# All five blocks of engine programs opened with the option that leaves out GpSimd's drain at the block's end

## What was changed

The option `no_gpsimd_drain=True` is given where each block is opened. With it the drain instruction of GpSimd that closes a block is left out. The programs inside the blocks, their semaphores and the waits at the end of GpSimd's programs stay as they are, and so does the meeting of all engines at the block's end.

```diff
@@ setup @@
-                with nc.Block() as block:
+                with nc.Block(no_gpsimd_drain=True) as block:
```

## The computation

```python
def reference(x, router_w, router_b, wq, wk, wv, w_qkv, w_out, centroids, ln_g, ln_b, W1, b1, W2, b2):
    x = x + attn_a(layernorm(x), router_w, router_b, wq, wk, wv)
    x = x + ffn(layernorm(x), centroids, ln_g, ln_b, W1, b1, W2, b2)
    x = x + attn_b(layernorm(x), w_qkv, w_out)
    x = x + ffn(layernorm(x), centroids, ln_g, ln_b, W1, b1, W2, b2)
    return x                                  # x is (16, 512, 128) f32
# attn_a: the 128 highest-scored of a row's 512 tokens (rw = x . router_w + router_b)
#   finally take the mirrored token: output[b, i] = x[b, 511 - i]; all others are 0
#   (a first write of softmax attention at the same places is overwritten)
# ffn: each token goes to the one of 8 experts with the highest x . centroid;
#   y = x + relu(norm(x) @ W1[e] + b1[e]) @ W2[e] + b2[e], with F = 512
# attn_b: 16 heads of 8, rotary positions, softmax over 512 tokens, output projection
```

## Where the time went without the edit

| | before |
|---|---|
| median of three runs | 1517.57 us (1516.8 to 1518.55) |
| the profiled execution, its own time | 1516.53 us |
| its span | 1514.7 us |
| granted TensorE clock, mean | 0.886 of full speed |
| busy share | TensorE 79%, VectorE 74%, ScalarE 59%, GpSimd 43% |

### One profiled run, no edit

How to read it: one execution, slowest core, us unless ns; L and a number is a source line. 1 busy time by engine, 2 the same in 40 slices (tenths; PEclk the granted TensorE clock), 3 DMA queues, 4 the chain that set the end, 5 groups by cost and what they waited for, 6 DMA issues and landing times. The chain is left out here.

```text
span 1514.7 us, 32921 instructions
## 1 busy us (share of the span) xinstructions
PE 1195.3 (79%) x8239; PEld 616.6 (41%) x8240; DVE 1128.1 (74%) x3361; ACT 895.9 (59%) x2005; POOL 651.8 (43%) x766
## 2 busy tenths in 40 slices
PE   4145279992189899999989989989998988719997
PEld 4135279991022223233233323323322322219997
DVE  6898356654478998898898889889889886236664
ACT  4256245550004777777777777777777777705564
POOL 3227735551243145355435535635543522144554
PEclk8655589995557999999999999999999999959999
DMA  7022423320321332232233124233223310023332
GB/s 237 0 85 94 129 82 102 102 87 25 69 48 41 53 74 52 61 64 71 52 64 86 51 55 88 54 69 64 74 49 64 71 36 23 7 71 98 102 103 66
DMA packets 92186, 107.03 MB, mean 71 GB/s; under 512 B 12523, under 2 KB 77348, under 8 KB 92068
## 3 DMA queue, kind: packets, MB, share of 16 engines
q1 hardware_dynamic: 80064, 78.27, 22.9%
q0 software_dynamic: 10752, 26.30, 5.1%
q10 hardware_dynamic: 1252, 1.08, 0.3%
HBM read 61.74 MB, written 43.07 MB: 69 GB/s over the span
## 5 line engine op out<-in xcount | busy, mean ns | idle before, releaser
L1105 DVE TENSOR_REDUCE neg<-p_max 128x1 f32<-128x512 f32 x1024 | 677.8, 680 | 118.8 <-PE p_max L1341 118.2
L1248 ACT ACTIVATE prob<-p_s 128x512 f32<-128x512 f32 x1024 | 562.8, 599 | 241.4 <-PE p_s L1313 234.1
L1341 PE MATMUL p_max<-k_t,q_t 48*128 48x512 bf16 x1024 | 336.9, 398 | 68.1 <-DVE neg L1105 35.8
L1313 PE MATMUL p_s<-q_t,k_t 64*128 64x512 bf16 x1024 | 334.4, 385 | 29.1 <-ACT prob L1248 27.3
L1327 PE MATMUL p_o<-prob,val 128*32 128x512 f32 x2048 | 273.8, 606 | 10.5 <-ACT o_t L1254 9.5
L782 ACT ACTIVATE hid<-p_hid,pack 128x128 f32<-128x128 f32 x576 | 164.2, 368 | 177.8 <-PE p_hid L742 177.8
L1341 PEld LDWEIGHTS p_max<-k_t,q_t 48*128 48x128 bf16 x1024 | 72.2, 94 | 393.3 <-DVE neg L1105 336.7
L751 PE MATMUL p_res<-w_sb,hid 128*128 x1152 | 155.1, 278 | 1.3 <-DVE res L709 1.1
L742 PE MATMUL p_hid<-xn_t,w_blk 128*128 128x128 f32 x1152 | 155.3, 279 | 0.0
L697 DVE COPY w_blk<-w_sb 128x512 f32 x144 | 61.5, 427 | 120.9 <-PE p_hid L742 85.0
L742 PEld LDWEIGHTS p_hid<-xn_t,w_blk 128*128 128x128 f32 x1152 | 143.2, 195 | 0.2 <-issue 0.2
(11 more groups left out here) (228 smaller groups left out, 1533.2 us busy)
## 6 DMA issues: line engine op xcount, KB each, us to landing
x_blk<-sorted SPq DMA_DIRECT2D x144, 128.5 KB, 2.0
kept<-parts SPq DMA_DIRECT2D x32, 384.0 KB, 2.9
q_t<-kept SPq DMA_DIRECT2D x192, 64.0 KB
k_t<-kept SPq DMA_DIRECT2D x192, 64.0 KB
xb<-x SPq DMA_DIRECT2D x16, 256.0 KB, 3.8
xr<-x SPq DMA_DIRECT2D x16, 256.0 KB, 3.2
q_t<-neg_t SPq DMA_DIRECT2D x192, 4.0 KB
sorted<-pads SPq DMA_DIRECT2D x2, 1028.0 KB, 7.3
```

Source lines behind the costliest of these rows:

```text
L1105: dve.tensor_reduce(neg[:, j, 2 * g + a:2 * g + a + 1], max_bank(n)[:], AX.X, ALU.max, negate=True)\
L1248: act.activation(prob[s % 2][:, k, :], p_s[k % 2][:], ACT.Exp, scale=SCALE)\
L1313: pe.matmul(p_s[k % 2][:], k_t[b % 3][rows, h // 2, t * P:(t + 1) * P], q_t[b % 3][rows, h // 2, :], start=True, stop=True).then_inc(s_don ...
L1341: pe.matmul(max_bank(n)[:], q_t[b % 3][rows, g, j * P:(j + 1) * P], k_t[b % 3][rows, g, :], start=True, stop=True).then_inc(max_done, 1)
```

## Expected

No arithmetic engine was taken to bound the kernel where the change acts; block ends wait for GpSimd. The ends sum to 6.0 + 5.8 + 7.4 + 5.8 = 25 us, less a fifth about 20, so 1497 us, range 1490 to 1513.

## On the chip

Change in run time: -1.7%.

| | before | after |
|---|---|---|
| median of six runs beside each other | 1516.3 us (1514.87 to 1518.55) | 1491.06 us (1490.02 to 1492.62) |
| ratio to before, with its 95% interval | | 0.9833 (0.982 to 0.9845) |
| span of the profiled execution | 1514.7 us | 1488.3 us |

The kernel became 25.2 us faster. Each engine executes as many instructions as before. The first part of the page of the changed kernel: busy us, share of the span and number of instructions of each engine.

What follows compares the result with a forecast made beforehand.

Steps and rivals of the forecast that it cites:

- The step that priced the drain of an experts end: At each experts end, 8.6 us less 2.3 for DMA landing and 0.5 for the engines' meeting leaves about 5.8 us.
- The rival: At block ends, the 5.8 us are GpSimd's DMA semaphore wait or later sequencer code; kernel stays at 1517 us; chance 0.19.
- The deduction of a fifth: Off the 25 us for all ends, for GpSimd's own end waits, register work and branches, which stay: about 20 us.
- The upper bound: Gain at the ends of route, experts, attention and experts again: 6.0 + 5.8 + 7.4 + 5.8 = 25 us.
- Two terms of the bound: Route's end, 8.8 us less 2.3 and 0.5: 6.0; attention's end, 7.9 us left after pads move, less 0.5: 7.4.
- Setup's end gives nothing: Between setup and route: no gain, as GpSimd had no DMA out, was done early, and VectorE idles only 0.5 us.

## Afterwards

### Why the prediction was right

**The cause.** The main cause of the 25.2 us (1516.3 to 1491.06 us) is that GpSimd's drain takes about 5.9 us at the end of each block in which GpSimd has issued indirect DMAs. That time lay on the path in four blocks. The drain is no row of the trace; its time is the difference between an end with it and one without. From the start of GpSimd's last DMA to the next block or the end, the two experts ends went from 8.6 to 2.7 us, route's from 8.8 to 3.6 and attention's from 11.4 to 6.1. This makes 22.4 us of the 26.4 us by which the profiled span fell. With the drain back in the two experts blocks alone the kernel took 1505.02 us, and of the four ends just their two were long again, 8.6 and 8.9 us.

**The forecast was 1497 us, within 1490 to 1513.** The measured 1491.06 us lies near the fast edge of that range. It comes from two differences: the ends gave 22.4 us where 20 were forecast, and route became 3.7 us shorter inside, which no step of the forecast had. The second was luck.

**The step that priced the drain of an experts end held.** From the 8.6 us it took 2.3 us for the DMA's landing and 0.5 us for the meeting of the engines, read from setup's end where GpSimd had no DMA out, and gave the remaining 5.8 us to the drain. The experts ends became 6.0 and 5.9 us shorter. The rival was that the time is spent in the completion of the DMAs, with nothing left for the drain to do. It fell: with a memset behind GpSimd's last wait, that memset started 2.4 us after the last DMA's start, and after its 7 us there were still 6.3 us to the next block. The Trainium skill, *DMA: Bandwidth & Descriptors*, section *Anatomy of one DMA — SWDGE (gpsimd) path*, gives a DMA of this path a fixed cost of about 2.0 us, most of it the receipt of the write. The trace agrees in the size, with 2.3 us to landing and 2.4 us to GpSimd's next instruction; how much of that is the receipt, no run shows.

**The deduction of a fifth was wrong.** The upper bound of the gain was 25 us, and a fifth was taken off for waits, register work and branches of GpSimd's own, which made 20. A fifth of 5.8 us is 1.2 us, and the experts ends had nothing of that size in them. After the DMA's 2.4 us only 2.7 - 2.4 = 0.3 us remain in the changed kernel.

**Two terms of the bound were mis-sized the other way.** Route was put at 6.0 us and gave 5.2; attention was put at 7.4 and gave 5.3. After attention the DMA engines work until about 1337 us, 4 us after the last indirect issue of GpSimd, and the next block opens at 1339.2, about 2 us later. Without a drain these 2 us are still there, and of them the bound had set aside only the 0.5 us of the meeting. What fills the rest was not tried, nor why route's end keeps about a microsecond more than that of experts. The ends together gave 22.4 us, between the 20 forecast and the 25 of the bound.

**"Setup's end gives nothing" missed an effect.** At the end itself nothing was paid: VectorE was idle for 0.5 us with and without the drain, and for 0.52 us when GpSimd was made to reach its drain after VectorE's last instruction. But with setup's drain alone put back the kernel took 1497.57 us, and its trace has route 3.7 us longer. In the kernel before, three of route's 64 indirect DMA issues start 0.01 to 0.02 us after VectorE has begun a pair of adds, and take 2.1 us instead of 0.96. The timeline of the kernel before, and below it that of the changed kernel, where the issue starts 0.09 us ahead of the pair:

```profile
121.97 2.46 DVE L565 SCALAR_TENSOR_TENSOR tiles<-mirrored,chosen,tiles  x8 [0.61 <-issue]
122.27 0.96 POOL L638 DMA_INDIRECT sorted<-tiles,row_i  x1 [0.30 <-issue]
123.54 1.05 POOL L638 DMA_INDIRECT sorted<-tiles,row_i  x1 [0.30 <-issue]
...
126.15 1.28 DVE L586 TENSOR_TENSOR tiles<-tiles,h_f 128x512 f32 x2
126.16 2.12 POOL L638 DMA_INDIRECT sorted<-tiles,row_i  x1 [0.30 <-issue]
...
128.58 0.96 POOL L638 DMA_INDIRECT sorted<-tiles,row_i  x1 [0.30 <-issue]
```

```profile
123.05 0.96 POOL L638 DMA_INDIRECT sorted<-tiles,row_i  x1 [0.30 <-issue]
...
125.57 0.96 POOL L638 DMA_INDIRECT sorted<-tiles,row_i  x1 [0.30 <-issue]
125.66 1.27 DVE L586 TENSOR_TENSOR tiles<-tiles,h_f 128x512 f32 x2
...
126.83 0.97 POOL L638 DMA_INDIRECT sorted<-tiles,row_i  x1 [0.30 <-issue]
```

An issue that starts inside the pair ends 2.13 us after the pair's start. This holds for 126.16 + 2.12 - 126.15 in the kernel before. It also holds for 126.16 + 1.96 - 125.99 in a kernel without any drain, in which a memset of 0.38 us pushed the issue 0.17 us into the pair. And it holds for an issue that meets only the end of a pair: in the kernel before one starts 1.10 us behind a pair's start (106.96 against 105.86), takes 1.04 us and ends 2.14 us after it. By these three the issue is held until the adds are through. Shorter operations did not hold it visibly: the issue at 122.27 us runs beside eight operations with two inputs in SBUF, 2.46 us together, and takes 0.96. The Trainium skill, *SBUF — State Buffer*, section *SBUF: two separate sides*, says that VectorE and GpSimd share one pair of ports as a lock, which a VectorE operation with two inputs in SBUF takes against a GpSimd operation that reads SBUF, and that whichever starts first blocks the other. The trace agrees for GpSimd behind VectorE, as these adds have two such inputs; that the issue reads SBUF itself is not shown by a run. In the other order no wait shows here: the pair that began 0.09 us after an issue took 1.27 us.

The 0.1 us that decides this arises in one issue. Counted from route's first issue, the starts up to the eighteenth agree within 0.04 us in the seven traces without a memset in route. The eighteenth then takes 1.05 to 1.07 us in the three traces with setup's drain (123.54 us above) and 0.96 in the six without it (123.05 above). Both start 1.56 to 1.57 us behind the first of the eight short operations, so VectorE's place doesn't tell them apart, and why the one takes longer is open. All three traces with that drain have the long issues, and the four without it and without a memset in route don't. Part of the gain is thus an alignment that another edit can lose again.

### What to carry to other kernels

Look at each end of a block in the timeline. If GpSimd has issued DMAs in the block and its program already waits for their semaphores, subtract the DMA's landing and the cost of a meeting of the engines from the gap; what is left was the drain in the experts blocks, 5.9 us each, and leaving it out gave all of it back. Where other DMAs are still under way, as after attention, this sum comes out too high: it said 7.4 us and 5.3 were gained. In a block in which GpSimd issues no DMA there is nothing to gain directly, even where GpSimd arrives last. When an edit far away makes a long row of GpSimd's DMA issues faster or slower, compare their starts with VectorE's long two-input operations (the pair here takes 1.28 us) before looking for a deeper cause.

### What the runs showed of the hardware that was not expected

- The drain's cost does not depend on how long ago the DMAs landed (6.3 us to the next block after a delay of 7 us), and hardly on their number (8.62 us for an end with 72 DMAs since the last drain, 8.63 and 8.90 us with 136). It is paid once after the DMAs: a second drain right behind, with an empty block and its meeting, added 0.3 and 0.7 us in all. In a block without DMAs, with GpSimd arriving last, the gap stayed at 0.52 us.
- A shift of about 0.1 us between GpSimd and VectorE decided on 3.7 us in route. In the kernel before, seven issues with a long one among them take 10.10 us (126.16 to 136.26), just as long as VectorE's round (126.15 to 136.25), so that the next pair is met at the same place, three times in a row.
